# Node stages of a graph network rewritten: 640 nodes a step on 128 partitions, skewed steps, all transfers from the sync engine

**Profiler page.** How to read it: one execution, slowest core, us unless ns; L and a number is a source line. 1 busy time by engine, 2 the same in 40 slices (tenths; PEclk the granted TensorE clock), 3 DMA queues, 4 the chain that set the end, 5 groups by cost and what they waited for, 6 DMA issues and landing times. The chain is left out here.

```text
span 6124.2 us, 167124 instructions
## 1 busy us (share of the span) xinstructions
PE 5123.3 (84%) x54616; PEld 4229.5 (69%) x54616; DVE 4266.9 (70%) x10027; ACT 2935.4 (48%) x8897; POOL 4280.5 (70%) x3229
## 2 busy tenths in 40 slices
PE   2799999999999999999999923588888888888870
PEld 1488888888888888888888812366666666666660
DVE  5277878787877777787878723476676666666662
ACT  0277777777777777777777612222222222222220
POOL 0068888888888888888888820377777777777760
PEclk9999999999999999999999955699999999999995
DMA  4267667676766677677767633344444444444432
GB/s 172 73 130 126 122 115 122 115 121 116 121 116 120 117 118 119 118 119 117 120 116 121 109 96 119 87 101 100 101 101 101 101 101 101 100 101 101 101 94 116
DMA packets 666101, 683.23 MB, mean 112 GB/s; under 512 B 213072, under 2 KB 596600, under 8 KB 666048
## 3 DMA queue, kind: packets, MB, share of 16 engines
q0 software_dynamic: 309856, 303.73, 33.3%
q1 hardware_dynamic: 328392, 353.31, 20.0%
q10 hardware_dynamic: 27800, 25.60, 1.3%
HBM read 457.00 MB, written 225.31 MB: 111 GB/s over the span
## 5 line engine op out<-in xcount | busy, mean ns | idle before, releaser
L990 POOL DMA_INDIRECT acc<-e_outs,e_slot x1600 | 2737.3, 1711 | 810.8 <-issue 612.7
L1025 POOL DMA_INDIRECT e_xg<-table,e_idx x1600 | 1531.9, 957 | 854.1 <-issue 513.3
L1047 PE MATMUL psum<-fc,e_hid 64*125 64x224 f32 x3200 | 821.1, 377 | 75.2 <-ACT e_hid L1272 68.5
L1122 PE MATMUL psum<-e_mapped,e_same 125*125 125x194 f32 x3200 | 739.0, 352 | 12.7 <-DVE e_mapped L1476 5.8
L1312 ACT ACTIVATE e_mapped<-psum 125x448 f32<-125x448 f32 x800 | 435.5, 544 | 545.6 <-PE psum L1110 545.6
L1047 PEld LDWEIGHTS psum<-fc,e_hid 64*125 64x125 f32 x3200 | 530.1, 184 | 224.0 <-issue 217.2
L1122 PEld LDWEIGHTS psum<-e_mapped,e_same 125*125 125x125 f32 x3200 | 498.7, 186 | 242.4 <-issue 193.3
L1388 ACT ACTIVATE e_agg_sb<-psum 128x480 f32<-128x480 f32 x200 | 114.2, 571 | 1133.6 <-PE psum L1213 1089.5
L1568 DVE TENSOR_TENSOR e_msg<-e_xg,psum 125x1024 f32<-125x1024 f32 x200 | 244.2, 1221 | 589.4 <-DMA e_xg<-table,e_idx 304.5
L1053 PE MATMUL psum<-e_xw,e_hot 64*125 64x160 f32 x3200 | 649.9, 323 | 0.0
L1096 PE MATMUL psum<-ident,e_msg 125*128 125x125 f32 (+1 forms) x4800 | 646.7, 270 | 0.0
(11 more groups left out here) (166 smaller groups left out, 10393.9 us busy)
## 6 DMA issues: line engine op xcount, KB each, us to landing
e_ef<-in_ef SPq DMA_DIRECT2D x400, 250.0 KB
e_keyrow<-in_src_row SPq DMA_DIRECT2D x200, 500.0 KB
e_row_of<-in_dst_row SPq DMA_DIRECT2D x400, 125.0 KB
nodes_acc<-acc SPq DMA_DIRECT2D x60, 468.8 KB
acc<-e_outs,e_slot POOLq DMA_INDIRECT x1600, 3.7
e_xg<-table,e_idx POOLq DMA_INDIRECT x1600
acc<-e_win_outs SPq DMA_DIRECT2D x200, 96.0 KB
e_xw<-table SPq DMA_DIRECT2D x400, 40.0 KB
```

Source lines behind the costliest of these rows:

```text
L990: pool.indirect_dma_start(k.acc[layer][j % ACCS], bass.IndirectOffsetOnAxis(ap=slot[b][:, j:j + 1], axis=0), outs[b][:, j, :], None, compu ...
L1025: pool.indirect_dma_start(xg[b][:, j, :], None, k.table[layer], bass.IndirectOffsetOnAxis(ap=idx_in[b][:, j:j + 1], axis=0)).then_inc(gath ...
L1047: return nc.tensor.matmul(w_ps[q % 2][0:P, j * WCOLS:(j + 1) * WCOLS], hid[b][half:half + 64, cols:cols + P], fc2[half:half + 64, 0:WCOLS] ...
L1122: ins = nc.tensor.matmul(sums_ps[0:P, j * SUMS:(j + 1) * SUMS], same[b][:, 2 * q + j, :], row, start=True, stop=True)
```

**Timings so far.**

| what | us |
|---|---|
| median time | 6120.44 |
| profiled execution: time | 6126.05 |
| profiled execution: span | 6124.2 |
| first load of node stage 0 | 106.46 |
| first instruction of edge stage 0 | 265.07 |
| first load of node stage 1 | 3581.80 |
| first instruction of edge stage 1 | 3902.99 |
| first load of node stage 2 | 5978.80 |
| busy over the span: PE, DVE, ACT, POOL | 5123.3, 4266.9, 2935.4, 4280.5 |
| mean granted clock of TensorE | 0.943 |

**Reference program.**

```python
h = jnp.maximum(_layernorm(x, axis=-1), 0.0)
x = x + _L0_gnn_ref(h, edge_attr_3, edge_attr_64, ..., edge_index)
h = jnp.maximum(_layernorm(x, axis=-1), 0.0)
x = x + _L1_gnn_ref(h, node_vec1, src, dst, edge_attr_4, edge_attr_64, ...)

# layer 0; layer 1 has the same form, multiplied by node_attr per node
skip_s = s @ W_skip0                                # (N,64) @ (64,96)
skip_v = jnp.einsum('nmi,mk->nki', v, W_skip1)
s = s @ W_nl0                                       # the tables that edges gather
v = jnp.einsum('nmi,mk->nki', v, W_nl1)
...                                                 # messages per edge, summed by node
out_s = agg_s @ W_out_s + skip_s
out_v = jnp.einsum('nmi,mk->nki', agg_v, W_out_v) + skip_v
fs = jax.nn.silu(out_s[:, :MUL0])
gate = jax.nn.sigmoid(out_s[:, MUL0:MUL0 + 32])
gv = gate[:, :, None] * out_v
return jnp.concatenate([fs, gv.reshape(N, -1)], axis=-1)
```

**Patch.**

- Node stages: a step takes 640 consecutive nodes, 5 on each of 128 partitions; the tenth step has 490 nodes on 98 partitions. Loads have three buffers, most others two, `y` and a few small ones one. The steps are written out rather than looped, and skewed: each engine works on different steps at a time (VectorE sums step n + 1 before it gates step n, ScalarE copies out step n - 2).
- All transfers of the node stages, stores too, are issued by the sync engine; stores of the maps are issued three steps late.
- The maps: the last 32 channels of four node groups are transposed together; the large matmul has 320 columns (288 before), and a small one adds to 64 of them. The squares of the norm move to ScalarE. The copies out of PSUM are one or two per group of nodes (three or four before).
- Setup: the 19 zero transfers move into node stage 0 (issued by GpSimd there). The reductions `ends` come earlier in VectorE's order, and their round trip through memory is issued by ScalarE. There are 12 more small loads of weights (the vector map is loaded four times for each layer), and `attr_c` is loaded in the new order of nodes, in two transfers.
- The tables and sums in memory keep their order, and the edge stages are not touched.

The core of the diff:

```diff
-            sp.dma_start(k.attr_c[:, :], attr).then_inc(s_weights, 16)
+            by_node = attr.rearrange("p t -> (p t)")
+            whole = (STEP_COUNT - 1) * STEP
+            sp.dma_start(k.attr_c[:, 0:NT - NB].rearrange("p (n t) -> p n t", t=NB),
+                         by_node[0:whole].rearrange("(n p t) -> p n t", p=128, t=NB)).then_inc(s_weights, 16)
+            sp.dma_start(k.attr_c[0:lanes_of(STEP_COUNT - 1), NT - NB:NT],
+                         by_node[whole:NODES].rearrange("(p t) -> p t", t=NB)).then_inc(s_weights, 16)
             sp.wait_ge(s_cleared, 1)
-            n = 1
+            n = 2
...
-                    (b[:, 0:32], w[l]["lin_v"]),
                     (a[64:96, t0:t0 + 32], w[l]["skip_v"]), (a[96:128, t0 + 32:t0 + 64], w[l]["skip_v"]),
-                    (b[:, 32:64], w[l]["skip_v"]),
+                    (b[0:32, 0:32], w[l]["lin_v"]), (b[0:32, 32:64], w[l]["skip_v"]),
+                    (b[32:64, 0:32], w[l]["lin_v"]), (b[32:64, 32:64], w[l]["skip_v"]),
+                    (b[64:96, 0:32], w[l]["lin_v"]), (b[64:96, 32:64], w[l]["skip_v"]),
+                    (b[96:128, 0:32], w[l]["lin_v"]), (b[96:128, 32:64], w[l]["skip_v"]),
                     (fc1[0:64, 0:64], w[l]["fc1"]), (fc1[64:128, 64:128], w[l]["fc1"]),
...
-            sp.wait_ge(s_ends, 8)
-            sp.dma_start(k.spans, ends[:, :]).then_inc(s_spans, 16)
-            sp.wait_ge(s_spans, 16)
-            sp.dma_start(ends_row[:, :, :].rearrange("p g e -> p (g e)"),
-                         k.spans.rearrange("(o g) e -> o (g e)", o=1).to_broadcast([128, 8 * GROUPS])
-                         ).then_inc(s_spans, 16)
...
             pool.wait_ge(s_mask, 5)
-            pool.wait_ge(s_cleared, 1)
-            zero_past_nodes(pool, k, 0)
-            for copy in range(1, ACCS):
-                for m in range(ZERO_PARTS):
-                    zero_part(pool, k, 0, copy, m)
         @block.scalar
         def _(act):
+            act.wait_ge(s_ends, 8)
+            act.dma_start(k.spans, ends[:, :]).then_inc(s_spans, 16)
+            act.wait_ge(s_spans, 16)
+            act.dma_start(ends_row[:, :, :].rearrange("p g e -> p (g e)"),
+                          k.spans.rearrange("(o g) e -> o (g e)", o=1).to_broadcast([128, 8 * GROUPS])
+                          ).then_inc(s_spans, 16)
             for c in range(CHUNKS):
                 act.wait_ge(s_sum, c + 1)
                 if c:
...
+STEP = 128 * NB
+STEP_COUNT = -(-NODES // STEP)
+TABLE, SKIP = slice(0, CH), slice(CH, MAPS)
+def lanes_of(n):
+    return min(STEP, NODES - n * STEP) // NB
+def step_rows(flat, n):
+    return flat[n * STEP:n * STEP + lanes_of(n) * NB, :].rearrange("(p t) c -> p (t c)", t=NB)
...
 def node_phase(nc, k, phase, x_in, x_out):
...
+        def some(name, shape, count=2):
+            return [sb(f"{name}{b}", shape) for b in range(count)]
+        x = some("x", [128, NB, CH], LOADS)
         if combine:
...
+            acc = some("acc", [128, ACCS, NB, OUT], LOADS)
...
+            h_a, h_b = some("h_a", [128, NB, 128]), some("h_b", [128, NB * V_CH])
+            hT_a, hT_b = some("hT_a", [128, NB, 128]), some("hT_b", [128, 2, 128])
...
             maps_a, maps_b = k.maps_a[phase], k.maps_b[phase]
...
+                def load(n):
+                    b, p = n % LOADS, lanes_of(n)
+                    sp.dma_start(x[b][0:p, :, :].rearrange("p t c -> p (t c)"),
+                                 step_rows(x_in, n)).then_inc(s.loaded[b].semaphore, 16)
                     for a in range(copies):
...
+                        sp.dma_start(acc[b][0:p, a, :, :].rearrange("p t c -> p (t c)"),
+                                     step_rows(k.acc[last][a], n)).then_inc(s.loaded[b].semaphore, 16)
+                def store_x1(n):
+                    p = lanes_of(n)
+                    s.x1_ready.reached(sp, n + 1)
+                    sp.dma_start(step_rows(x_out, n), x1[n % 2][0:p, :, :].rearrange("p t c -> p (t c)")
+                                 ).then_inc(s.x1_stored[n % 2].semaphore, 16)
+                def store_maps(n):
+                    b, p = n % 2, lanes_of(n)
+                    s.copied.reached(sp, (n + 1) * NB)
+                    for flat, part in ((k.table[phase], TABLE), (k.acc[phase][0], SKIP)):
+                        sp.dma_start(flat[n * STEP:n * STEP + p * NB, :].rearrange("(p t) c -> p t c", t=NB),
+                                     maps[b][0:p, :, part]).then_inc(s.maps_stored[b].semaphore, 16)
+                for n in range(STEP_COUNT + 3):
+                    if n == 0:
+                        for m in range(min(LOADS - 1, STEP_COUNT)):
+                            load(m)
+                    if n + LOADS - 1 < STEP_COUNT:
+                        if n:
+                            (s.x1_ready if combine else s.centred).reached(sp, n)
+                        load(n + LOADS - 1)
+                    if combine and 0 <= n - 1 < STEP_COUNT:
+                        store_x1(n - 1)
+                    if project and 0 <= n - 3 < STEP_COUNT:
+                        store_maps(n - 3)
+                for b in (0, 1):
+                    steps = len(range(b, STEP_COUNT, 2))
+                    if combine:
+                        s.x1_stored[b].reached(sp, 16 * steps)
+                    if project:
+                        s.maps_stored[b].reached(sp, 32 * steps)
             choose(sp, program)
+        if phase == 0:
+            @block.gpsimd
+            def _(pool):
+                zero_past_nodes(pool, k, 0)
+                for copy in range(1, ACCS):
+                    for m in range(ZERO_PARTS):
+                        zero_part(pool, k, 0, copy, m)
         @block.vector
         def _(dve):
...
+                done = 0
...
+                def normed(n):
+                    b, p = n % 2, lanes_of(n)
...
+                    by = bc(rstd[0:p, :], 2, 128)
+                    nc.vector.scalar_tensor_tensor(h_a[b][0:p, :, :], cent[b][0:p, :, 0:128], 0.0, by, ALU.max, ALU.mult)
+                    nc.vector.scalar_tensor_tensor(
+                        h_b[b][0:p, :].rearrange("p (t c) -> p t c", c=V_CH), cent[b][0:p, :, 128:CH], 0.0,
+                        bc(rstd[0:p, :], 2, V_CH), ALU.max, ALU.mult).then_inc(s.normed.semaphore, 1)
+                if combine:
+                    summed(0)
+                for n in range(STEP_COUNT + 1):
+                    if combine and n + 1 < STEP_COUNT:
+                        summed(n + 1)
+                    if n < STEP_COUNT:
                         if combine:
...
+                            gated(n)
                         if project:
...
+                            centred(n)
+                    if project and n:
+                        normed(n - 1)
+                    if project and n < STEP_COUNT:
+                        spread(n)
...
+            def turned(n):
+                b, p = n % 2, lanes_of(n)
+                s.transposed.reached(act, n + 1)
+                nc.scalar.activation(hT_a[b][:, 0:4, 0:p], k.banks[0].rearrange("r (t p) -> r t p", t=4)[:, :, 0:p],
+                                     ACT.Copy)
+                nc.scalar.activation(hT_a[b][:, 4, 0:p], k.banks[1][:, 0:p], ACT.Copy)
+                nc.scalar.activation(hT_b[b][:, 0, 0:p], k.banks[1][:, 128:128 + p], ACT.Copy)
+                nc.scalar.activation(hT_b[b][0:V_CH, 1, 0:p], k.banks[1][0:V_CH, 256:256 + p],
+                                     ACT.Copy).then_inc(s.turned.semaphore, 1)
+            def copied(n):
...
                 for t in range(NB):
...
+                    m = n * NB + t
+                    bank = k.banks[2 + m % 6]
+                    s.mapped.reached(act, m + 1)
                     if phase == 1:
...
+                        nc.scalar.activation(maps[b][0:p, t, TABLE], bank[0:p, TABLE], ACT.Copy,
+                                             scale=k.attr_c[0:p, m:m + 1])
+                        nc.scalar.activation(maps[b][0:p, t, SKIP], bank[0:p, SKIP],
+                                             ACT.Copy).then_inc(s.copied.semaphore, 1)
                     else:
...
+                        nc.scalar.activation(maps[b][0:p, t, :], bank[0:p, 0:MAPS],
+                                             ACT.Copy).then_inc(s.copied.semaphore, 1)
...
-                act.wait_ge(skip_stored, STEPS * 16)
+                sigmoid(0)
+            for n in range(STEP_COUNT + 2):
+                if project and 0 <= n - 1 < STEP_COUNT:
+                    root(n - 1)
+                if combine and n + 1 < STEP_COUNT:
+                    sigmoid(n + 1)
+                if project:
+                    if n < STEP_COUNT:
+                        squares(n)
+                    if 0 <= n - 1 < STEP_COUNT:
+                        turned(n - 1)
+                    if 0 <= n - 2 < STEP_COUNT:
+                        copied(n - 2)
...
+                for n in range(STEP_COUNT):
+                    b, p = n % 2, lanes_of(n)
```

(184 more changed lines are left out.)

165 lines of the change are left out of this document (25 added, 140 removed).

**Estimate beforehand.** The prediction took transfers to bound node stages 1 and 2, with TensorE then limiting stage 1 and VectorE stage 2. Savings of 80 + 153 + 6 + 20 = 259 us gave 5861 us, range 5810 to 5905.

**After the run.** Run time went down by 4.0%.

The changed kernel takes 5876.85 us (median of 4 runs, 5872.49 to 5881.34) against 6120.85 us (4 runs). The ratio is 0.960, 95% interval 0.9584 to 0.9617. The profiled execution has a span of 5870.6 us against 6124.2; it is the fastest of the four runs of its kernel, so the spans differ by 253.6 us where the medians differ by 244.0.

The account below looks back on a forecast made before the run.

Parts of the forecast that it names:

- The main cause: Node stages 1 and 2: transfers on 125 partitions use 5 of 16 DMA engines; 128 partitions would spread over all 16.
- about three times faster: Node stages: the speed-up expected of 128-partition transfers over the 120 to 130 GB/s moved with 125 partitions.
- Stage 2: Last node stage: transfers fall to some 4.4 us a step, VectorE's 4.5 us sets the pace; about 66 us, 80 saved.
- the path that was named: Last node stage: VectorE, at 4.5 us a step, sets the pace instead of transfers at some 4.4 us.
- the allowance for the stage's start and end: Last node stage: 21 us beside the ten steps, within the forecast of about 66 us.
- Stage 1: Second node stage: TensorE sets the pace at 13.5 us a step; with the fill 168 us, 153 saved.
- ScalarE's stalls at a store's issue: Second node stage: ScalarE's stalls of up to 10.75 us when it issues a store go away.
- Stage 0: First node stage: already close to TensorE's limit, 44.29 us busy of 50, so it gains only 6 us.
- The last stores: End of the first node stage: the only part of that stage expected to gain, 6 us.
- these matmul times stay: Node stages: assumed unchanged matmul times, 1.32 us for a pair of 288-column matmuls, growing with 320 columns.
- The zeros beside the stage: First node stage: the zero transfers moved out of the setup run beside it on engines that were idle.
- Setup: Before the first node stage: weight loads no longer queue behind zeros; rhat's stores move up about 20 us despite 12 more small loads.

**Why the prediction was right, and where a term was off.**

**The main cause, forecast rightly: the node stages' transfers ran on about a third of the DMA engines.** With 125 partitions the DMA share (the mean busy share of the core's 16 DMA engines) stood at 0.32 with 120 to 130 GB/s, near 5/16. The forecast was that 128 partitions would use all 16. The kernel before with nothing changed but 128 partitions in its node stages took 5894.94 us, 223 us less than the 6118.14 measured beside it; the changed kernel with nothing undone but that, on 125 partitions, took 6095.19 us, 218 us more than the 5876.85 of the full change. With 126 partitions it took 5909.34 us. Where loads ran without pause the share was 1.01 with 128 partitions, 0.90 with 126, and 0.26 while the last step of the latter kernel loaded its 116 partitions. The Trainium skill, DMA: Bandwidth & Descriptors, section "Why a DMA increments its semaphore by 16 and not by 1", says that a transfer goes over the largest number of engines up to 16 that divides the slowest dimension of both sides, so 128 partitions give 16. By that rule 125 gives 5, 126 gives 14 and 116 gives 4; the shares of 0.32, 0.90 and 0.26 agree with 5/16 = 0.31, 14/16 = 0.88 and 4/16 = 0.25. The other part of the forecast, about three times faster, held only for loads alone (409 GB/s); with stores among them, in the last node stage, it was 304 GB/s, 2.4 times the 128 of the changed kernel on 125 partitions.

**Stage 2, forecast 80 us saved, measured 79.9, but by another pace.** The prediction took 4.4 us a step for transfers, at the 399 GB/s of the zeros, and let VectorE's 4.5 us set the pace. Measured were 304 GB/s and 5.86 us a step, with VectorE busy 24.89 of 35 us. Transfers still set it, so the path that was named is wrong here. Ten steps cost 14 us more than forecast (58.6 against 45), and the allowance for the stage's start and end, 21 us, was 14 too large (65.5 - 58.6 = 6.9). That the two cancel is luck.

**Stage 1, forecast 153 us saved, measured 149.4.** The forecast said that TensorE would take over at 13.5 us a step; it does, at 13.34, with 45.38 of 50 us busy. The matmul has 352 columns and not 320, which makes 10.4 us of maps instead of 10; the hand-over was shorter in return. The stage's start and end took about 40 us where the forecast had 33 (172.2 + 1.8 for one faster step - 10 x 13.34 = 40.6), because the first transpose came 34.4 us after the first load. ScalarE's stalls at a store's issue, which the forecast put at up to 10.75 us, reached 24.13 us in the kernel before. They went away as forecast, but as a symptom: with 128 partitions alone, ScalarE still issuing, the longest was 1.46 us, and with the sync engine issuing on 125 partitions it was 12.3 us.

**Stage 0, forecast 6 us saved, measured 11.3.** The last stores behave as forecast: from the end of their issue to the edge stage's first transfer it was 9.7 us (255.34 to 265.07) and is 5.2 (237.44 to 242.59). Two of the ten steps took 11.55 and 11.57 instead of 13.34 us, which is 3.6 us that the forecast's assumption "these matmul times stay" left out. Windows of the first of them, of an ordinary step and of the second (start:end, length, busy time of PE, PEld, DVE, ACT and POOL with instructions, granted TensorE clock, DMA share, GB/s):

```profile
120.00:131.00 11.00, 9.85 (x27) 5.05 (x25) 4.37 (x8) 3.63 (x11) 0.00 (x0) 0.72 1.02 414
...
158.00:171.00 13.00, 11.85 (x27) 6.04 (x27) 4.37 (x8) 3.63 (x11) 0.00 (x0) 0.50 0.31 94
...
185.00:196.00 11.00, 9.85 (x27) 5.07 (x25) 4.37 (x8) 3.63 (x11) 0.00 (x0) 0.66 0.27 83
```

The granted clock is 0.72 and 0.66 in the short steps and 0.50 in the ordinary one, and the first two pairs of 352-column matmuls in each short step took 0.86 us instead of 1.54. The kernel with the zeros put back had no such step in stage 0 and took 151.2 us there, and the one with attr_c in whole rows, whose stage 0 is that of the full change, had none either and took 151.4; so this part of the gain isn't the change's own in every run. What is left of the 11.3 us is found in the starts of the steps: 5.9 us behind the last step's first transpose (26.1 to 20.2 us, the last stores among them, forecast as 6), 1.3 us in steps of 13.34 us where they took 13.48 on average, and 0.6 us before the first transpose. The zeros beside the stage cost nothing, as forecast: 151.4 us with them, 151.2 without.

**Setup, forecast 20 us saved, measured 11.2: the term that was mis-sized.** The forecast let the stores of rhat move up by about 20 us with the zeros gone, in spite of 12 more small loads, and priced nothing for the new loads of attr_c. The stores moved up by 12.4 us. Three differences between kernels add up to the 11.2 us. With 128 partitions alone the setup ended at 113.6 us instead of 106.5: 7.1 us more, and attr_c, in pieces of 20 bytes, is all that is new in it. The full change with the zeros put back ended its setup at 119.6: 6.0 us more, where the 12 small loads are new (by their rows 16 of them take 7.8 us to issue, so 12 some 5.8 us; the earlier reductions and ScalarE's round trip are new too). Without the zeros it ended at 95.3: 24.3 us less. The missing term is the attr_c one: with attr_c in whole rows the setup ended at 88.5 us, 18.0 earlier than before the change, close to the 20 of the forecast.

**What the rest of the rewrite is worth.** Between the kernel that has the 128 partitions alone and the full change lie 18 us of the medians (5894.94 and 5876.85, measured on different occasions, where the kernel before took 6118.14 and 6120.85), and in the profiles 20.8 us: 18.3 in the setup, 6.0 in stage 2, 1.8 in stage 1, less 2.3 in stage 0 and 3.0 in the edge stages, whose code is the same. So skew, third buffer, one queue and fewer copies, most of the diff by its length, bring 5 to 6 us in the node stages. On 125 partitions the same rewrite was worth 23 us (6118.14 to 6095.19). In stage 1 the shorter step (13.34 instead of 14.8 us) is given back by the later first transpose (34.4 instead of 21.8 us after the first load), because VectorE sums and centres the second step before it finishes the first.

**What to carry to other kernels.**

Compare the DMA share of a transfer-bound stretch with k/16, where k is a whole number of DMA engines: the flat 0.32 here was not a full memory system but 5 of 16 engines, and the count of partitions in the access pattern is the first thing to look at. Repair that before the order of the work. With the transfers more than twice as fast, long stalls at issue vanished by themselves, waits for stores fell from 130.4 to 10.1 us, and a skew that looked necessary was worth a few us. A setup made of many small loads is slowed by what moves beside them or stands ahead of them: moving the large transfers into a later stage gave 24.3 us, whole rows in place of pieces of 20 bytes 6.8 us. Whether issuing the small pieces last would do as much was not run.

**What the runs showed of the hardware.**

- The issue of a transfer can block its engine for long when earlier ones are still moving: the second attr_c transfer, of only 98 pieces of 20 bytes, took 12.00 us to issue behind 1,152 such pieces and 3.2 MB of loads, 24.07 us with the zeros beside it; a transfer of three whole rows in the same place, behind 125 whole rows and the same loads, took 4.16 us. The first attr_c transfer took 9.7 to 9.9 us whatever its pieces were. That points to a queue which the earlier pieces still fill; it wasn't tried by itself.
- Loads and stores of the node stages together reached 274 to 304 GB/s at a DMA share of 0.81 to 0.92 on 16 engines, so 330 GB/s at full share (304 / 0.92). The loads alone that open stage 2 moved 409 GB/s at 1.01, and in the setup before the change, with the zeros, it was 399 GB/s at 0.99. On 5 engines the same mixture of loads and stores moved 128 GB/s at 0.32, which is 400 at full share. So the loss comes with the mixture on many engines and not with the mixture alone; its cause is open.
- The granted clock reads 1.00 in node stage 0 before the change and 0.50 in node stage 1 (of 2.4 GHz, so 1.2 GHz), yet the pairs of 288-column matmuls take 1.32 us in both. The reading of stage 0 doesn't fit its matmuls. In the kernel with attr_c in whole rows it reads 1.00 through all of stage 0 as well, with steps of the ordinary 13.34 us. The reading of 0.66 in a later window of the changed kernel does fit: two pairs in it took 0.86 instead of 1.54 us.
